# One fused kernel: the largest entry of w2 over all partitions, by DRAM and VectorE in place of a GpSimd reduction, with new order tables

## The chip, the cores and the metric

The kernel runs on one core of a Trainium2 chip. The metric is the device time of one execution in microseconds. The core has the engines TensorE (PE in the profile, PEld for its weight loads), VectorE (DVE), ScalarE (ACT), GpSimd (POOL) and SyncE (SP, which here only issues DMAs). Each engine runs its own list of instructions in order and waits on semaphores.

## The reference

A gated cross-attention followed by a gated sparse feed-forward layer (FFN), on 32 batches of 64 rows and 512 columns:

```python
n = layernorm(x)
q = einsum('oc,bcn->bon', Wq, n) + bq;  k, v = the same from ctx with Wk, Wv
att = softmax(einsum('bcn,bcm->bnm', q, k), axis=-1)          # 512 x 512 for each batch
x = x + tanh(g_xattn) * (gamma * einsum('bcm,bnm->bcn', v, att) + ctx)
f = layernorm(x)                                              # 2048 rows of 512
inter = f @ c1.T @ c2.T                                       # rank 16, 1792 columns
idx = the argmax of each block of 32 columns of inter         # 56 of 1792 are picked
h = relu(w1[idx] . f);  out = sum over idx of h * w2[idx]
x = x + tanh(g_ffn) * out
```

The kernel computes the FFN densely with a mask: all 1792 columns of f @ w1.T, with a large negative number added to those not picked, relu, and then a product with all of w2. To keep single precision, the operands of the big products are split into a high and a low half in fp16. For that w1 is scaled by a power of two row by row, and w2 by row times one power of two that is common to all of its rows. That common scale needs the largest scaled entry of w2 over all 128 partitions.

## The kernel before, in words

Two batches make a pair (128 rows on the partitions), of which there are 16; two pairs make a tile of 256 rows, of which there are 8. Attention runs by pair and the FFN by tile.

A pair's steps, each a small function on one engine with the pair's number (the names are used below): stats, power, xn, xn_high, xn_low (layernorm and its split); ctx_high, ctx_low (split of ctx); proj_q, proj_k, proj_v on PE with q_high, q_low, k_high, k_low, v_scale, v_high, v_low after them; then four times (p, i) energy (PE, L1040), energy_max (DVE, L867), energy_exp (ACT, L688), p_high (ACT, L699), p_low (DVE, L877), and the transposing DMAs turn_high and turn_low (SP, L483). recip, recip_out (SP, L495) and recip_in (SP, L502) take the softmax's reciprocals to DRAM (tensor spare) and back as a row on each partition. weigh_high and weigh_low (PE, L1057, L1067) multiply by v, normed (DVE, L889) scales, residual (POOL, L573) adds, and res_stats, res_sum, res_power, y, y_high, y_low and turn_x2 (SP, L509) make the transposed input of the FFN. rank (PE, L1079 to L1081), rank_high, rank_low (DVE, L909), then four times mask (PE, L1092) and pick (DVE, L920, L927), and turn_mask (SP, L516) make the mask.

A tile's steps on PE are up (L1107 adds the mask, L1110 to L1112 multiply by w1) and down (L1126 to L1128 multiply by w2); ACT's relu and DVE's h_low stand between, and store and send end it. up(0, 0, 0), the first of them, waits for the masks of pairs 0 and 1. down(0, 0, 0) waits for all of w2's split halves.

Before that, w1 and w2 are brought in 42 loads of 256 KB through six slots (load_weights): w1 once, for its scale (w1_sum, w1_scale), its split (w1_high, w1_low) and its transposing DMA (turn_w1), and w2 twice, first for its maxima (w2_sum on ACT) and then for its split (w2_high, w2_low). Between the two passes stands the common scale: w2_largest on DVE reduces to one number a partition (gmax column 0, L949), w2_all on POOL (L605) takes the maximum over the partitions with one partition_all_reduce, and w2_scale on DVE (L953 to L961) makes the powers of two.

The order of all steps on every engine is written out in tables: each step has a number (a beat), relative to its pair (PAIR_FIRST for pair 0, PAIR_SECOND for pair 1, PAIR_ITEMS for pairs 2 to 14, PAIR_LAST), its tile (TILE_FIRST, TILE_ITEMS, TILE_LAST) or to nothing (WEIGHT_ITEMS). plan() adds the offsets and sorts, and each engine takes its own steps from the sorted list. The beats set an order and no time: a step starts when its engine comes to it and its semaphores are there.

Of the kernel before, what the change touches and what calls it, by code (L numbers as in the profile page):

```python
# [44 lines left out]
PAIR_FIRST = [(-351.82, "power"), (-346.43, "ctx_high"), (-345.73, "stats"), (-338.18, "xn"),  # L45
              (-289.49, "stats_sum"), (-288.36, "ctx_low"), (-281.55, "proj_k"), (-237.64, "xn_high"),
              (-223.18, "z_ctx"), (-221.75, "xn_low"), (-194.81, "proj_q"), (-152.03, "q_high"),
              (-149.07, "k_high"), (-146.89, "q_low"), (-139.39, "k_low"), (-138.84, "proj_v"),
              (-119.13, "v_scale"), (-115.75, "z_add"), (-113.87, "energy", 0), (-100.75, "v_high"),
              (-96.96, "energy_max", 0), (-96.33, "v_low"), (-89.06, "energy_exp", 0), (-86.61, "energy", 1),  # L50
              (-85.02, "p_high", 0), (-77.56, "energy_max", 1), (-68.77, "energy", 2), (-66.08, "turn_v"),
              (-63.55, "p_low", 0), (-60.56, "energy_exp", 1), (-54.09, "turn_high", 0), (-50.91, "energy_max", 2),
              (-49.57, "p_high", 1), (-39.07, "turn_low", 0), (-38.16, "p_low", 1), (-26.5, "energy_exp", 2),
              (-22.55, "load"), (-14.76, "turn_low", 1), (-9.7, "energy", 3), (-7.95, "p_high", 2),
              (-6.31, "energy_max", 3), (-5.63, "energy_exp", 3), (-2.37, "turn_high", 1), (4.43, "recip"),
              (6.19, "p_high", 3), (8.24, "p_low", 2), (9.31, "turn_high", 2), (18.81, "recip_out"),
              (25.45, "turn_high", 3), (31.35, "weigh_high"), (32.41, "turn_low", 2), (34.56, "p_low", 3),
              (39.49, "recip_in"), (41.37, "turn_low", 3), (47.57, "weigh_low"), (63.64, "normed"),
              (72.46, "residual"), (73.28, "res_stats"), (73.33, "res_power"), (77.99, "y"), (78.07, "res_sum"),
              (78.11, "y_high"), (83.38, "y_low"), (87.37, "turn_x2"), (98.17, "rank"), (110.41, "rank_high"),  # L60
              (111.35, "rank_low"), (113.76, "mask", 0), (118.67, "pick", 0), (124.85, "mask", 1),
              (142.08, "pick", 1), (144.2, "mask", 2), (159.46, "pick", 2), (163.3, "mask", 3),
              (164.18, "pick", 3), (171.54, "turn_mask")]

PAIR_SECOND = [(-162.29, "stats"), (-162.12, "z_ctx"), (-159.21, "stats_sum"), (-150, "power"), (-92.22, "xn"),
               (-92.17, "ctx_high"), (-87.86, "xn_high"), (-86.9, "xn_low"), (-78.44, "proj_q"),
               (-72.58, "ctx_low"), (-70.57, "q_high"), (-69.92, "proj_k"), (-65.81, "z_add"), (-60.91, "q_low"),
               (-55.08, "proj_v"), (-47.4, "k_high"), (-43.45, "load"), (-38.42, "v_scale"), (-37.32, "k_low"),
               (-37.23, "v_high"), (-34.6, "energy", 0), (-33.49, "energy_max", 0), (-31.05, "energy_exp", 0),
               (-30.5, "v_low"), (-27.49, "p_high", 0), (-24.59, "energy", 1), (-24.37, "p_low", 0),  # L70
               (-24.07, "energy_max", 1), (-18.92, "turn_low", 0), (-17.73, "energy", 2),
               (-17.03, "energy_exp", 1), (-14.57, "energy_max", 2), (-11.91, "turn_high", 0),
               (-7.21, "energy_exp", 2), (-6.69, "p_high", 1), (-6.25, "energy", 3), (6.31, "turn_high", 1),
               (6.69, "p_high", 2), (6.8, "p_low", 1), (22.55, "energy_max", 3), (22.92, "turn_high", 2),
               (24.73, "energy_exp", 3), (25.52, "recip"), (33.83, "p_low", 2), (41.06, "turn_low", 1),
               (43.62, "recip_out"), (43.77, "turn_v"), (44.34, "p_high", 3), (45.07, "p_low", 3),
               (47.64, "turn_high", 3), (49.61, "turn_low", 2), (55.72, "turn_low", 3), (59.47, "weigh_high"),
               (60.84, "recip_in"), (63.81, "weigh_low"), (70.11, "normed"), (73.77, "residual"),
               (74.72, "res_stats"), (76.16, "res_sum"), (78.69, "res_power"), (79.11, "y_high"), (83.52, "y"),
               (85.8, "y_low"), (85.97, "turn_x2"), (90.85, "rank"), (91.1, "rank_high"), (94.3, "rank_low"),  # L80
               (95.05, "mask", 0), (97.21, "pick", 0), (97.6, "mask", 1), (98.02, "pick", 1), (98.17, "mask", 2),
               (102.6, "pick", 2), (107.7, "mask", 3), (108.62, "pick", 3), (111.48, "turn_mask")]

# [1099 lines left out]
```

## Time and profile before

| | us |
|---|---|
| median of 3 runs (lowest to highest) | 560.06 (559.32 to 561.68) |
| the profiled execution's own time | 560.13 |
| its span, first to last instruction | 558.0 |

| engine | busy us | share of the span |
|---|---|---|
| PE | 474.6 | 85% |
| DVE | 424.8 | 76% |
| ACT | 336.4 | 60% |
| POOL | 183.6 | 33% |

The shares are averages over two stages that differ. In the page's 40 slices PE is busy 1 to 5 tenths for the first eight slices, and 9 tenths or more from the tenth on; the granted clock of PE is between 5 and 9 tenths in the first nine slices and 9 (90% or more) after them. So the table of engines is to be read beside the table by stretch. The profiled execution's own time is 2.13 us above its span.

### The profile page before, as it was taken

Reading aid. Unit: us, or ns where it says so; the run is one execution under the profiler, and the core shown is the slowest. Engines: PE = TensorE matmul, PEld = TensorE weight load, DVE = VectorE, ACT = ScalarE, POOL = GpSimd, SP = SyncE. Lnnn points to the kernel's source line nnn. Section 1 sums busy time; section 2 is a strip of 40 time slices with the busy share of each in tenths; the row PEclk is TensorE's granted clock in tenths of the full one; section 3 lists DMA queues with packets and bytes.
Section 4 is the critical chain, followed back from the end, with each engine's and each line's share of the span. In section 5 each row is a group of like instructions: output and inputs, shape, how many; then the busy total and the mean of one; then the engine's idle time right before and its main releaser. Section 6 shows DMA issues by size and latency. Waiting matters only on the chain.

```text
span 558.0 us, 9301 instructions
## 1 busy us (share of the span) xinstructions
PE 474.6 (85%) x3140; PEld 297.5 (53%) x3140; DVE 424.8 (76%) x647; ACT 336.4 (60%) x624; POOL 183.6 (33%) x179
## 2 busy tenths in 40 slices
PE   2305535189999999999999999999999999999997
PEld 1202222137754776477647754775467546754863
DVE  2856568779989998988889889888979898834211
ACT  4878776658856676667666756675658575410110
POOL 5445251666751313131414141314141323020000
PEclk9965657559999999999999999999999999999999
DMA  7899799688967785777676847574949392921000
GB/s 241 215 195 219 183 252 189 140 189 209 172 143 151 158 144 129 154 140 142 126 157 122 161 118 165 122 160 115 150 78 184 94 153 76 168 73 37 20 1 38
DMA packets 220095, 79.27 MB, mean 142 GB/s; under 512 B 205584, under 2 KB 206224, under 8 KB 220048
## 3 DMA queue, kind: packets, MB, share of 16 engines
q1 hardware_dynamic: 220048, 78.68, 66.8%
q8 instruction: 25, 0.41, 0.3%
q14 instruction: 22, 0.18, 0.1%
HBM read 25.10 MB, written 4.26 MB: 53 GB/s over the span
## 4 chain that ended last, share of the span: by engine, by line
PE 61%; DVE 10%; DMA 8%; issue 6%; SPq 6%; ACT 5%; POOL 3%; DVEq 0%; POOLq 0%; ACTq 0%
PE psF L1126 8%; PE psF L1128 7%; PE psF L1127 7%; PE psF L1110 7%; PE psF L1111 6%; PE psF L1112 6%; PE psA L1057 4%; SPq L483 4%; PE ring L1040 3%; PE ring L1008 3%; DMA pt<-ph 3%; PE psM L1092 2%; DMA w1s<-w 2%; PE psF L1107 2%; PE psA L1067 2%
## 5 line engine op out<-in xcount | busy, mean ns | idle before, releaser
L1110 PE MATMUL psF<-x,w1s 128*128 128x256 f16 x448 | 122.3, 273 | 0.0
L1111 PE MATMUL psF<-x,w1s 128*128 128x256 f16 x448 | 122.1, 273 | 0.0
L1112 PE MATMUL psF<-x,w1s 128*128 128x256 f16 x448 | 122.1, 273 | 0.0
L688 ACT ACTIVATE pe<-ring,nmax 128x512 f32<-128x512 f32 x128 | 86.1, 679 | 17.2 <-DVE nmax L867 17.2
L1126 PE MATMUL psF<-w2h,hh 128*128 128x512 f16 x224 | 85.6, 382 | 0.9 <-DVE hl L973 0.9
L877 DVE SCALAR_TENSOR_TENSOR ph<-pe,ph 128x1024 f16<-128x1024 f32 x64 | 81.9, 1280 | 5.5 <-ACT ph L699 3.2
L867 DVE TENSOR_REDUCE nmax<-ring 128x2 f32<-128x1024 f32 x64 | 78.0, 1219 | 9.9 <-PE ring L1040 9.4
L1127 PE MATMUL psF<-w2h,hl 128*128 128x512 f16 x224 | 84.9, 379 | 0.0
L1128 PE MATMUL psF<-w2l,hh 128*128 128x512 f16 x224 | 84.9, 379 | 0.0
L699 ACT ACTIVATE ph<-pe 128x1024 f16<-128x1024 f32 x64 | 67.3, 1052 | 1.6 <-DMA pt<-ph 0.7
L747 ACT ACTIVATE hh<-psF 128x512 f16<-128x512 f32 x56 | 33.0, 590 | 57.7 <-PE psF L1112 57.5
L1040 PE MATMUL ring<-ks,qs 128*128 128x512 f32 x128 | 49.9, 476 | 12.1 <-ACT pe L688 8.9
L973 DVE SCALAR_TENSOR_TENSOR hl<-psF,hh 128x512 f16<-128x512 f32 x56 | 38.3, 684 | 26.1 <-ACT hh L747 26.1
L559 POOL TENSOR_TENSOR xs<-xn,xs 128x512 fp32r<-128x512 f32 x16 | 20.4, 1274 | 95.9 <-ACT xs L655 95.8
L1110 PEld LDWEIGHTS psF<-x,w1s 128*128 128x128 f16 x448 | 43.9, 98 | 11.4 <-issue 5.5
L573 POOL TENSOR_TENSOR res<-att,res 128x512 f32<-128x512 f32 x16 | 20.6, 1288 | 88.2 <-DVE att L889 88.2
L927 DVE TENSOR_TENSOR eq<-psM,bmax 128x496 fp8e4<-128x496 f32 x64 | 39.2, 613 | 10.4 <-DVE bmax L920 3.4
L1111 PEld LDWEIGHTS psF<-x,w1s 128*128 128x128 f16 x448 | 43.9, 98 | 5.5
L1112 PEld LDWEIGHTS psF<-x,w1s 128*128 128x128 f16 x448 | 43.8, 98 | 5.0
L920 DVE TENSOR_REDUCE bmax<-psM 128x16 f32<-128x512 f32 x64 | 39.4, 615 | 7.9 <-PE psM L1092 7.4
L1092 PE MATMUL psM<-c2s,ts 128*128 128x512 f32 x64 | 32.9, 514 | 11.6 <-DVE eq L927 9.4
L1126 PEld LDWEIGHTS psF<-w2h,hh 128*128 128x128 f16 x224 | 21.8, 97 | 35.5 <-issue 17.2
(118 smaller groups left out, 860.3 us busy)
## 6 DMA issues: line engine op xcount, KB each, us to landing
stage<-in_w SPq DMA_DIRECT2D x42, 256.0 KB, 3.2
ct<-in_ctx SPq DMA_DIRECT2D x16, 256.0 KB, 3.0
xt<-in_x SPq DMA_DIRECT2D x16, 256.0 KB, 2.9
rows<-spare SPq DMA_DIRECT2D x32, 128.0 KB, 2.9
out<-res SPq DMA_DIRECT2D x16, 256.0 KB, 3.0
pt<-ph SPq DMA_TRANSPOSE x128, 3.2
hl<-in_c SPq DMA_DIRECT2D x1, 896.0 KB, 5.0
hh<-in_c SPq DMA_DIRECT2D x1, 256.0 KB, 5.7
```

Of the source, the lines that this page charges most:

```text
L688: act(pe[:, n % ESLOTS, k, :], bank(7 * p + 3 + i)[:, k, :], ACT.Exp, bias=nmax[:, n % 4, k:k + 1], accum_out=ssum[:, p % 4, col:col + 1]) ...
L699: act(ph[:, n % HSLOTS, 0, :, :], pe[:, n % ESLOTS, :, :], ACT.Copy, scale=PSC).then_inc(s_phi, 1)
L867: eng.tensor_reduce(nmax[:, n % 4, :], bank(7 * p + 3 + i)[:, :, :], AX_X, ALU.max, negate=True).then_inc(s_emax, 1)
L877: eng.scalar_tensor_tensor(out=ph[:, n % HSLOTS, 1, :, :], in0=pe[:, n % ESLOTS, :, :], scalar=PSC, in1=ph[:, n % HSLOTS, 0, :, :], op0=AL ...
L1040: last = mm(bank(r)[:, k, :], qs[:, p % 2, b, n:n + P], ks[:, p % 2, b, :], start=True, stop=True)
L1092: mm(psM[:, 0:hi - lo], ts[:, :], c2s[:, lo:hi], start=True, stop=True).then_inc(s_mps, 1)
L1110: mm(o, w1s[:, 0, c, cols], xh, start=False, stop=False)
L1111: mm(o, w1s[:, 1, c, cols], xh, start=False, stop=False)
L1112: last = mm(o, w1s[:, 0, c, cols], xl, start=False, stop=(c == NC - 1))
L1126: mm(o, hh[:, u, cols], w2h[:, u, :], start=(u == 0), stop=False)
L1127: mm(o, hl[:, u, cols], w2h[:, u, :], start=False, stop=False)
L1128: last = mm(o, hh[:, u, cols], w2l[:, u, :], start=False, stop=(u == NU - 1))
```

## The change

It does three things. w2_all leaves POOL and becomes a DMA of the 128 numbers of gmax column 0 to a DRAM tensor gspare; a new step w2_back, a second DMA, brings them back as a row of 128 on each partition (tile every); both are issued by SP, and w2_back waits for w2_all to land. w2_scale on DVE waits for w2_back, takes the maximum of the 128 with one more instruction, and goes on as before. c1_scale gets a wait of its own for the second group of small loads, since it now stands ahead of more_casts. And all order tables are new.

```diff
+        every = sb("every", [P, P], F32)
+        gspare = nc.dram_tensor("gspare", (P, 1), F32, kind="Internal").ap()
+        s_gout, s_gin = sem("gout"), sem("gin")
...
         @block.sync
+            def w2_all():
+                eng.wait_ge(s_gc, 2)
+                eng.dma_start(gspare, gmax[:, 0:1]).then_inc(s_gout, 16)
+
+            def w2_back():
+                eng.wait_ge(s_gout, 16)
+                eng.dma_start(every[:, :], gspare.rearrange("p o -> (p o)").partition_broadcast(P)).then_inc(s_gin, 16)
...
         @block.gpsimd
-            def w2_all():
-
-                eng.wait_ge(s_gc, 2)
-                eng.partition_all_reduce(gmax[:, 1:2], gmax[:, 0:1], P, RMAX).then_inc(s_gall, 1)
-                eng.wait_ge(s_gall, 1)
...
         @block.vector
             def c1_scale():
+                eng.wait_ge(s_more, 16 * NMORE)
...
             def w2_scale():
-                eng.wait_ge(s_gall, 1)
+                eng.wait_ge(s_gin, 16)
+                eng.tensor_reduce(gmax[:, 1:2], every[:, :], AX_X, ALU.max).then_inc(s_gc, 1)
+                eng.wait_ge(s_gc, 3)
                 eng.tensor_scalar(gmax[:, 0:1], gmax[:, 1:2], 1e-30, None, ALU.max).then_inc(s_gc, 1)
-                eng.wait_ge(s_gc, 3)
+                eng.wait_ge(s_gc, 4)
```

The order that the tables give, sorted by hand from the diff, at the places that the prediction speaks of. PE's list up to up(0, 0, 0) holds the same 42 steps in both, little moved.

```
DVE, pair 0's end
 before: energy_max 1 0, v_low 1, p_low 1 0, energy_max 1 1, w1_low 12, energy_max 1 2, normed 0
 after:  energy_max 1 0, v_low 1, c2_low, w1_low 10, energy_max 1 1, w1_scale 12, normed 0,
         res_stats 0, res_sum 0, p_low 1 0, energy_max 1 2
ACT, pair 1's last p_high
 before: energy_exp 1 3, xn 2, w2_sum 7, xn_high 2, w2_sum 8, rank_high 0, w2_sum 9, k_high 2,
         z_ctx 2, q_high 2, w2_sum 10, p_high 1 3
 after:  energy_exp 1 3, rank_high 0, p_high 1 3, xn 2, ...
PE, pair 1's product
 before: proj_q 2, proj_v 2, energy 2 0, mask 0 1, weigh_high 1, weigh_low 1
 after:  proj_q 2, weigh_high 1, proj_v 2, mask 0 1, energy 2 0, weigh_low 1
DVE, normed(1)
 before: v_scale 2, w2_largest, v_low 2, pick 0 1, energy_max 2 0, stats 3, normed 1
 after:  v_scale 2, normed 1, pick 0 1, res_stats 1, res_sum 1, pick 0 2, v_low 2, energy_max 2 0,
         w2_largest, energy_max 2 1
POOL
 before: z_add 2, w2_all, ctx_low 3, residual 1, power 3, res_power 1, y_low 1
 after:  z_add 2, residual 1, res_power 1, y_low 1, power 3, ctx_low 3
ACT, y of pair 1
 before: ..., y_high 1, y 1                  after: w2_sum 12, y 1, w2_sum 13, y_high 1
SP
 before: load_weights 31, turn_high 2 0, turn_low 2 0, turn_high 2 1, turn_x2 1
 after:  turn_v 2, w2_all, turn_x2 1, turn_high 2 0, w2_back, load_weights 30, turn_low 2 0
DVE, the masks of pair 1
 before: rank_low 1, w2_low 0, pick 1 0, pick 1 1, p_low 2 3, pick 1 2, k_low 3, pick 1 3
 after:  rank_low 1, energy_max 2 3, w2_scale, pick 1 0, p_low 2 2, recip 2, pick 1 1, p_low 2 3,
         pick 1 2, k_low 3, pick 1 3, w2_low 0
SP, the masks
 before: turn_mask 0, ..., load_weights 34 (waits for w2_low 0), turn_mask 1
 after:  turn_mask 0, load_weights 34 (waits for w2_low 0), turn_mask 1
PE in the tile loop, an odd pair's rank
 before: rank 9, down, energy 10 3, down, mask 9 0
 after:  rank 9, energy 10 3, down, mask 9 0
```

## Rows read from the trace of the kernel before

**Rows 1.** By stretch: length, engines' busy us (count), granted clock, DMA share, GB/s.
```profile
0.00:126.45 126.45, 51.80 (x194) 26.69 (x194) 84.16 (x148) 87.12 (x174) 61.88 (x55) 0.68 0.86 203
126.45:160.00 33.55, 31.56 (x255) 23.70 (x255) 31.70 (x52) 25.89 (x47) 23.05 (x19) 1.00 0.87 186
160.00:400.00 240.00, 240.00 (x1650) 150.42 (x1648) 215.65 (x313) 163.39 (x295) 72.18 (x79) 1.00 0.70 141
400.00:558.00 158.00, 151.24 (x1045) 96.69 (x1043) 93.33 (x138) 60.04 (x109) 26.45 (x27) 1.00 0.44 86
```

**Rows 2.** Order of PE in time: start, length, line, operation, idle before.
```profile
59.70 1.92 PE L1067 MATMUL psA<-pt,vt 128*64 128x512 f16 x8 [1.31 <-DMA pt<-ph]
...
126.45 0.28 PE L1107 MATMUL psF<-eqt,tieb 128*128 128x256 fp8e4 x1
...
277.17 0.38 PE L1126 MATMUL psF<-w2h,hh 128*128 128x512 f16 x1
...
277.82 0.22 PE L1079 MATMUL psM<-x,c1h 128*128 128x128 f16 x1
...
280.06 0.58 PE L1092 MATMUL psM<-c2s,ts 128*128 128x512 f32 x1
```

**Rows 3.** Chain that ended last, in time: start us, length us, what.
```profile
94.97 1.15 DVE att L889
...
96.19 2.89 issue
...
100.44 1.26 POOL res L573
```

**Rows 4.** Order of POOL in time around the reduction over partitions.
```profile
90.65 0.38 POOL L605 PARTITION_ALL_REDUCE gmax<-gmax  x1 [5.45 <-DVE gmax L949]
99.09 1.27 POOL L553 TENSOR_TENSOR cs<-ct,cs 128x512 fp32r<-128x512 f32 x1 [8.06 <-issue]
```

**Rows 5.** Order of ACT in time, pair 1's last exponentials and its p_high.
```profile
75.89 0.67 ACT L688 ACTIVATE pe<-ring,nmax 128x512 f32<-128x512 f32 x1
...
85.70 1.04 ACT L699 ACTIVATE ph<-pe 128x1024 f16<-128x1024 f32 x1
```

**Rows 6.** Order of SP's issues in time, pair 1.
```profile
81.60 0.44 SPq L495 DMA_DIRECT2D spare<-rec  x1
...
90.86 1.18 SPq L502 DMA_DIRECT2D rows<-spare  x2
...
107.86 1.23 SPq L509 DMA_TRANSPOSE x<-yh  x1
...
122.59 1.24 SPq L516 DMA_TRANSPOSE eqt<-eq  x1
```

**Rows 7.** Order of DVE in time: normed(0), the maximum, w2_scale first and last.
```profile
66.56 1.11 DVE L889 SCALAR_TENSOR_TENSOR att<-psA,vsc,rows 128x512 f32<-128x512 f32 x1
...
90.20 0.17 DVE L949 TENSOR_REDUCE gmax<-w2q 128x1 f32<-128x14 f32 x1
...
97.47 0.14 DVE L953 TENSOR_SCALAR gmax<-gmax 128x1 f32<-128x1 f32 x1
...
98.23 0.21 DVE L961 TENSOR_SCALAR ffn_scale<-tanhs,gexp 128x1 f32<-128x1 f32 x1
```

**Rows 8.** DMA issues of the page: count, KB each, median us to landing.
```profile
rows<-spare SPq DMA_DIRECT2D x32, 128.0 KB, 2.9
...
spare<-rec SPq DMA_DIRECT2D x16, 4.0 KB, 2.8
```

**Rows 9.** Groups by line on DVE: busy us, mean ns, idle before.
```profile
L877 DVE SCALAR_TENSOR_TENSOR ph<-pe,ph 128x1024 f16<-128x1024 f32 x64 | 81.9, 1280 | 5.5 <-ACT ph L699 3.2 <-DMA pt<-ph 1.1
...
L867 DVE TENSOR_REDUCE nmax<-ring 128x2 f32<-128x1024 f32 x64 | 78.0, 1219 | 9.9 <-PE ring L1040 9.4
...
L967 DVE SCALAR_TENSOR_TENSOR w2l<-stage,w2scale,w2h 128x512 f16<-128x512 f32 x7 | 5.7, 817 | 0.0
...
L801 DVE TENSOR_REDUCE rmax<-hh 128x1 f32<-128x512 f32 x1 | 0.7, 681 | 0.0
```

More of the change, by code:

```diff
@@ L42 @@
 RES = 6
[L45 to L82, printed above, removed]
@@ new lines @@
+PAIR_LAST = [(-89.62, "load"), (-67.91, "stats"), (-57.35, "ctx_high"), (-50.33, "stats_sum"), (-49.92, "power"),
+             (-24.41, "ctx_low"), (-22.04, "xn"), (-21.9, "xn_high"), (-17.69, "proj_k"), (-13.62, "k_high"),
+             (-10.09, "xn_low"), (-8.16, "proj_q"), (-6.42, "q_high"), (-3.05, "k_low"), (-2.19, "q_low"),
+             (1.56, "energy", 0), (2.19, "energy_max", 0), (4.11, "energy_exp", 0), (5.15, "proj_v"),
+             (8.69, "v_scale"), (10.21, "v_high"), (25.69, "z_ctx"), (26.85, "p_high", 0), (27.54, "v_low"),
+             (28.99, "energy", 1), (32.96, "energy_max", 1), (34.39, "energy", 2), (34.51, "turn_high", 0),
+             (37.8, "energy_max", 2), (38.52, "z_add"), (39.09, "energy_exp", 1), (42.43, "p_low", 0),
+             (43.13, "turn_v"), (43.78, "p_high", 1), (48.44, "energy_exp", 2), (49.98, "turn_low", 0),
+             (50.45, "p_low", 1), (52.64, "energy", 3), (53.77, "p_high", 2), (54.27, "energy_max", 3),
+             (58.46, "turn_high", 1), (59.41, "turn_high", 2), (61.87, "turn_low", 1), (62.85, "energy_exp", 3),
+             (67.6, "recip"), (68.22, "p_high", 3), (69.7, "turn_high", 3), (70.2, "recip_out"),
+             (72.13, "p_low", 2), (74.75, "turn_low", 2), (80.76, "p_low", 3), (81.72, "turn_low", 3),
+             (82.66, "recip_in"), (84.64, "weigh_high"), (90.54, "weigh_low"), (92.04, "normed"),
+             (104.65, "residual"), (115.74, "res_power"), (120.25, "res_stats"), (123.44, "y_high"), (124.06, "y"),
+             (125.97, "res_sum"), (154.33, "y_low"), (157.79, "turn_x2"), (160.2, "rank"), (165.83, "rank_high"),
+             (166.88, "rank_low"), (168.69, "mask", 0), (171.74, "pick", 0), (174.07, "mask", 1),
+             (182.03, "pick", 1), (184.64, "mask", 2), (194.83, "pick", 2), (204.78, "mask", 3),
+             (230.08, "pick", 3), (293.79, "turn_mask")]
@@ L321, in build @@
         s_w1t = [sem(f"w1t{i}") for i in range(WSLOTS)]
-        s_gc, s_gall, s_w2hi, s_w2sc, s_w2mx, s_w2lo, s_w2lp = (
-            sem(n) for n in ("gchain", "gall", "w2hi", "w2sc", "w2mx", "w2lo", "w2lp"))
+        s_gc, s_w2hi, s_w2sc, s_w2mx, s_w2lo, s_w2lp = (
+            sem(n) for n in ("gchain", "w2hi", "w2sc", "w2mx", "w2lo", "w2lp"))
         s_bn, s_pow, s_nmr, s_xn, s_xhi, s_xlo, s_chi, s_clo, s_zc, s_z = (
@@ L525, in _ @@
                   "turn_high": turn_high, "turn_low": turn_low, "recip_out": recip_out, "recip_in": recip_in,
-                  "turn_x2": turn_x2, "turn_mask": turn_mask, "send": send})
+                  "turn_x2": turn_x2, "w2_all": w2_all, "w2_back": w2_back, "turn_mask": turn_mask, "send": send})
             for k in range(RES):
@@ L617, in _ @@
             walk({"power": power, "ctx_low": ctx_low, "xn_low": xn_low, "z_add": z_add, "residual": residual, "res_power": res_power,
-                  "y_low": y_low, "w1_low": w1_low, "w2_all": w2_all, "w2_low": w2_low})
+                  "y_low": y_low, "w1_low": w1_low, "w2_low": w2_low})
         @block.scalar
@@ L741, in w2_high @@
                 eng.wait_ge(s_w[n % SLOTS], 16 * (n // SLOTS + 1))
-                eng.wait_ge(s_gc, 7)
+                eng.wait_ge(s_gc, 8)
                 act(w2h[:, u, :], stage[:, n % SLOTS, :], ACT.Copy, scale=w2scale[:, u:u + 1]).then_inc(s_w2hi, 1)
```

189 lines of the change are left out of this document (102 added, 87 removed), and 109 rows, old and new, of tables (TILE_FIRST, TILE_ITEMS, TILE_LAST, WEIGHT_ITEMS).

## The prediction

> **What bounds the kernel now.** I read the table by stretch first. From 160 to 400 us PE is busy all 240.00 us at a granted clock of 1.00, while DVE has 215.65; from 400 to the end PE has 151.24 of 158, and from 126.45 to 160 it has 31.56 of 33.55. Before 126.45 it has 51.80 of 126.45 at a mean clock of 0.68 [rows 1]. The instruction at 126.45 is the first FFN product, up(0, 0, 0) [rows 2]. So the program has a fill of 126.45 us, limited by a chain over all engines, and a loop of 431.55 us limited by PE, of which PE is idle only 2.0 + 0 + 6.8 = 8.8 us. The diff adds no PE work and moves almost none across up(0, 0, 0). The question is therefore when up(0, 0, 0) starts, and whether the loop stays full.
>
> The chain of waits, read next, shows where the fill loses time that the change touches: normed(1) starts at 94.97, then 2.89 us under "issue", then ctx_low(3), and residual(1) only at 100.44 [rows 3]. POOL's own order explains it: partition_all_reduce has a record of 0.38 us at 90.65, but the next instruction comes at 99.09 after 8.06 us under "issue" [rows 4]. The engine was thus held from 90.65 to 99.09, 8.4 us for one number a partition, and residual(1), two places behind it, waited for it.
>
> **The change part by part.** The profiled execution took 560.13 us on a span of 558.0, 2.13 around it; the median of the runs is 560.06, so sums made on the profile hold for it.
>
> *Removed: the POOL reduction.* normed(1) ends at 94.97 + 1.14 = 96.11, residual(1) starts at 100.44: 4.33 us late. In the new order residual(1) follows z_add(2) directly and ctx_low(3) stands behind y_low(1), so it starts about 0.1 after normed(1). All that follows it to up(0, 0, 0) is on the chain: gain 4.2 us. Bounds: 0 if something else holds POOL, 4.33 as above. I take 4.2, since the new list puts nothing else before it.
>
> *Moved: pair 0's and pair 1's attention ahead of weight work.* normed(0) starts at 66.56 [rows 7], but its product weigh_low(0) was done at 59.70 + 1.92 = 61.6 [rows 2]; before it on DVE stood energy_max(1, 2), which had to wait for energy_exp. The new list has normed(0) ahead of p_low(1, 0) and energy_max(1, 2): up to 66.56 - 61.6 = 4.9 us earlier. p_high(1, 3) runs at 85.70 although its exponentials ended at about 76.7 [rows 5]; in the new list only rank_high(0) stands between. recip_out(1) and recip_in(1) at 81.60 and 90.86 [rows 6] then need not wait for it, and the limit becomes weigh_low(1) behind proj_v(2) on PE. normed(1) gains between 0 (the early pairs hang on a DMA that is as late as before) and 85.70 - 76.7 = 9.0. Following the new lists with the durations of the old trace I come to 89 against 94.97: 6.0 us, which lies near the row of normed(0) (4.9) and is what I take. The first 45 us gain nothing: c1_scale now waits for its load ahead of w1_low(0), and ACT has more w1 steps ahead of pair 0's exponentials.
>
> From residual(1) to turn_x2(1) the old trace needs 107.86 - 100.44 = 7.4 us [rows 3, 6], and the steps between are the same. So turn_x2(1) would be issued 4.2 + 6.0 = 10.2 earlier, at 97.7.
>
> *Added: the round trip through DRAM.* Two DMAs of SP, with the neighbours spare<-rec (4.0 KB out, 2.8 us) and rows<-spare (128 KB to partitions, 2.9 us) [rows 8]. In the new order the maximum waits on ACT behind y(1), since w2_sum(13) stands between y(1) and y_high(1). With y(1) ending near 94.9, some 2.8 ahead of turn_x2(1), w2_sum(13) 0.8 later, energy_max(2, 0) and w2_largest on DVE, gmax is there at about 96.6 (before: 90.20 [rows 7]). w2_all lands 2.8 later at 99.4; w2_back stands behind turn_high(2, 0) on SP, is issued at about 100.3 and lands at 103.2. Behind w2_all on SP wait turn_x2(1) and pair 2's transposes, but y_low(1) ends near 97.8, after w2_all is gone, so that wait is covered; without that cover turn_x2(1) would be late by as much as gmax is. DVE reaches w2_scale at about 105.0, behind energy_max(2, 3): 1.8 us of slack. Should the maximum come later, pick(1, 0) and all behind it on DVE wait, us for us.
>
> w2_scale itself took 97.47 to 98.44, 0.97 us [rows 7]. The new maximum over 128x128 lies between the reduction of 128x14 at 0.17 [rows 7] and that of 128x512 at 0.68 [rows 9]; I take 0.28, a quarter of the way: 1.25 together.
>
> On POOL the maximum held the engine for 8.4 us [rows 4]; the two landings that replace it are 2.8 and 2.9 [rows 8], 5.7 with no compute engine held. The Trainium skill, "GPSIMD Engine Reference", section "4.1 Engine selection", speaks against the change: it names GpSimd, not VectorE, for a reduction along the partitions. By that rule the swap gains nothing and the sum would be that of rival 4; by the rows it is as below, and the rows do not bear the rule out for one number a partition.
>
> *Given back: DVE's list before pick(1, 3).* From turn_x2(1) to up(0, 0, 0) the old trace needs 126.45 - 107.86 = 18.6 us. In the new list DVE has between rank_low(1) and pick(1, 3) also energy_max(2, 3) (1.22), w2_scale (1.25) and p_low(2, 2) (1.28), and no w2_low(0) (0.82) [rows 9]: 2.9 more. load_weights(34) stands on SP ahead of turn_mask(1) and waits for w2_low(0), now behind pick(1, 3): 0.8 more. recip(2) and the hand-overs between steps I estimate at 0.3, two of the 0.14 to 0.21 us operations of rows 7. Together 4.0. It is the first pair's lead turned into other work that has to be done anyway; bounds 0 (DVE waits for the masks in any case) to 4.0 plus any lateness of the maximum.
>
> So up(0, 0, 0) starts at 97.7 + 18.6 + 4.0 = 120.3, that is 6.2 earlier. Of such a lead I expect to lose 1.5: DMAs land late under load (the share of the 16 DMA engines is 0.86 already in the fill [rows 1], and it gets shorter with the same bytes), bounds 0 and 4.
>
> *The loop.* PE's order in it changes a little, and there DVE at 215.65 of 240 has 10% to spare [rows 1]. The tightest place I find: an odd pair's rank starts at 277.82 and its mask at 280.06, with two down steps of 0.65 (277.17 to 277.82) and an energy between them [rows 2]; the new list has one down step, 1.6 us, about what rank, rank_high and rank_low need. Elsewhere masks and weigh steps move 2 to 4 places earlier with their producers on DVE. down(0, 0, 0) waits for w2's halves: w2_scale ends 8 us later than before, but up(0) takes some 30 us from its start and w2's last low halves stand at about the same places against pair 4's steps. I take the loop's idle time as unchanged, 8.8 us, bounds -4 and +9.
>
> Sum: -4.2 - 6.0 + 4.0 + 1.5 + 0 = -4.7; 560.13 - 4.7 = 555.4 us.
>
> **The rivals.**
> 1. *No change.* The lead of the early pairs does not arise, or the maximum comes late: what speaks for it is that gmax stands behind y(1) on ACT, that two DMAs follow in series, and that the mask of pair 1 stands behind it on DVE. Beyond its 1.8 us of slack each us costs one. With the maximum 6.5 us late (4.7 beyond the slack) the time is 560.1. Against it: landings of 2.8 and 2.9 are medians of 16 and 32 issues in a loaded machine.
> 2. *A larger gain.* The four microseconds given back on DVE are hidden by waits for the masks, or the loop's idle shrinks: 555.4 - 4.0 = 551.4, at most 549.5.
> 3. *Slower: the loop opens a gap.* Place: PE between rank and the first mask of an odd pair, once a tile, seven tiles with attention beside them. Price: if ACT or DVE is in another step when rank ends (p_low is 1.28, energy_max 1.22), PE waits up to 1.3 to 2 us each time. The gain of 4.7 is gone from 0.7 us a tile on; at 1.3 a tile the time is 555.4 + 9.1 = 564.5. For it: PE's cover there falls by 0.65. Against it: in the old trace PE never waited there, and h_low moves behind rank_low.
> 4. *The reduction's removal is not what counts* and the new tables alone carry the difference: without the 4.2 the time is 559.6, within rival 1.
>
> **How the numbers follow.** A measurement of this kernel tells about 0.5% (2.8 us) from no change: faster is below 557.3, slower above 562.9. The forecast has 0.48 (552 to 557.2), the larger gain 0.14, no change with rivals 1 and 4 together 0.22, slower 0.16. Faster is 0.62, same 0.22, slower 0.16. The range from 549.5 to 563 leaves out about 0.05 below and 0.15 above.
>
> **What would show it.** Right: up(0, 0, 0) near 121 to 122 with PE full behind it; POOL's residual(1) straight after normed(1), with no hole of 8 us; normed(1) near 89 to 91; the row of gspare landing before DVE comes to w2_scale. Wrong: DVE idle before w2_scale on a DMA; a PE idle sum beyond 12 us after up(0, 0, 0); normed(0) still after 65; w2's halves late for down(0, 0, 0).

## The result, and the profile after

The changed kernel takes 565.01 us (median of 6 runs, 564.14 to 565.67), the kernel before 559.73 on the same chip (6 runs): ratio 1.0085, 95% interval 1.006 to 1.011. It is slower by about 4.8 us where 4.7 us less were forecast, and it lies above the range's upper end of 563.0. The profiled execution took 564.92 us on a span of 562.8.

By stretch, to be held against [rows 1] (columns as there), with the cut at the first FFN product:

```profile
0.00:131.42 131.42, 53.49 (x194) 27.02 (x195) 88.76 (x152) 88.34 (x175) 58.35 (x53) 0.78 0.82 195
131.42:165.00 33.58, 31.15 (x253) 23.16 (x253) 32.52 (x44) 24.03 (x44) 25.68 (x20) 1.00 0.85 190
165.00:405.00 240.00, 238.92 (x1641) 149.68 (x1640) 213.26 (x316) 163.24 (x298) 84.58 (x81) 1.00 0.70 140
405.00:562.80 157.80, 153.05 (x1056) 97.66 (x1053) 94.93 (x139) 60.99 (x110) 25.65 (x27) 1.00 0.43 87
```

up(0, 0, 0) starts at 131.42 instead of 126.45 [rows 2], and from there to the end it is 562.8 - 131.42 = 431.4 us, as before (431.55). PE is idle for 8.3 us in it (8.8 before). The loss is all in the fill, and the loop is not touched. (Of the first eight of the 40 slices named under the time before, PE's busy tenths are 0 to 5 and not 1 to 5, and the last slice of all has 7; nothing here rests on that.)

The rows that answer [rows 4], [rows 3] and [rows 7], POOL's order in time first, then DVE's (start, length, line, operation, idle before):

```profile
91.99 1.26 POOL L585 TENSOR_TENSOR res<-att,res 128x512 f32<-128x512 f32 x1 [10.78 <-DVE att L896]
```

```profile
90.70 1.12 DVE L896 SCALAR_TENSOR_TENSOR att<-psA,vsc,rows 128x512 f32<-128x512 f32 x1 [0.56 <-PE psA L1076]
...
98.06 0.17 DVE L956 TENSOR_REDUCE gmax<-w2q 128x1 f32<-128x14 f32 x1
...
109.66 0.35 DVE L916 SCALAR_TENSOR_TENSOR ts<-psM,rinv,ts 128x128 fp32r<-128x128 f32 x1 [3.56 <-ACT ts L725]
...
113.10 0.29 DVE L960 TENSOR_REDUCE gmax<-every 128x1 f32<-128x128 f32 x1 [1.66 <-DMA every<-gspare]
```

The hole on POOL is gone: residual(1) follows normed(1) at once and starts 8.45 us earlier than in [rows 3]. The maximum is there at 98.2, 1.6 us behind the forecast. But w2_scale starts only at 113.10, on a DMA. Its wait for that DMA is 1.66 us; DVE came to it only at 111.44, because rank_low(1) (the row at 109.66) had waited 3.56 us for ACT's rank_high(1), which needs turn_x2(1). SP's issues in time, against [rows 6]:

```profile
98.25 0.34 SPq L510 DMA_DIRECT2D gspare<-gmax  x1
99.61 1.24 SPq L521 DMA_TRANSPOSE x<-yh  x1
100.95 1.25 SPq L487 DMA_TRANSPOSE pt<-ph  x1
107.52 0.33 SPq L514 DMA_DIRECT2D every<-gspare  x1
...
108.42 5.33 SPq L487 DMA_TRANSPOSE pt<-ph  x2
```

From 102.2 to 107.52 SP issues nothing. Its longest wait of these microseconds (what waits, for what, total, times, longest):

```profile
SPq L514 <- DMA gspare<-gmax: 5.3, 1, 5.3
```

This is w2_back waiting for the write to land. load_weights(30) and turn_low(2, 0) stand behind it on SP; turn_low(2, 0) goes out at 108.42, in e3_none (below, without the trip) at 102.79.

What the DMAs of 95 to 112 us took from issue to landing (the moment at which their semaphore tells that all has arrived; count, KB, us), against [rows 8]:

```profile
every<-gspare SPq DMA_DIRECT2D x1, 64.0 KB, 5.6
...
gspare<-gmax SPq DMA_DIRECT2D x1, 0.5 KB, 9.2
x<-yh SPq DMA_TRANSPOSE x1, 8.1
```

turn_x2(1) is issued 8.25 us earlier than before (99.61 against 107.86 [rows 6]) and lands at 107.7, where it took 2.72 before (107.86 to the product at 110.6). The 512 bytes of the maximum take 9.2 us to land. The chain of waits (start, length, what) runs through these transfers:

```profile
99.61 8.10 DMA x<-yh
...
109.76 5.99 DMA pt<-ph
```

Nor was there too much to move. In this stretch of 1 us (columns of [rows 1]) the 16 DMA engines stand still, while the write, turn_x2(1) and the transpose issued at 100.95 have not landed:

```profile
105.00:106.00 1.00, 0.00 (x0) 0.00 (x0) 1.00 (x1) 0.00 (x0) 0.01 (x1) 0.50 0.00 0
```

So the question is what keeps idle DMA engines from finishing 512 bytes, and how much of the 4.8 us it explains.

### The profile page after: what moved, and what is told of

The parts are those of the page before. It is cut to its first block, busy times and chain, and to the rows that moved or that the text cites. A ratio compares the mean times of both kernels' runs of the same rounds, so it can differ in the third digit from the quotient of the medians.

```text
span 562.8 us, 9297 instructions
## 1 busy us (share of the span) xinstructions
PE 476.6 (85%) x3140; PEld 297.5 (53%) x3140; DVE 429.5 (76%) x648; ACT 336.6 (60%) x624; POOL 194.3 (35%) x178
## 4 chain that ended last, share of the span: by engine, by line
PE 60%; DVE 8%; DMA 5%; issue 4%; ACT 2%; SPq 2%; POOL 1%; DVEq 0%; ACTq 0%; POOLq 0%
PE psF L1135 7%; PE psF L1137 7%; PE psF L1136 7%; PE psF L1119 7%; PE psF L1121 7%; PE psF L1120 7%; PE psA L1066 4%; PE ring L1049 3%; PE ring L1017 3%; DMA pt<-ph 2%; PE psF L1116 2%; PE psA L1076 2%; PE psM L1101 2%; DVE ph L884 1%; DMA x<-yh 1%
## 5 line engine op out<-in xcount | busy, mean ns | idle before, releaser
L884 DVE SCALAR_TENSOR_TENSOR ph<-pe,ph 128x1024 f16<-128x1024 f32 x64 | 84.3, 1318 | 13.8 <-ACT ph L705 12.9
L571 POOL TENSOR_TENSOR xs<-xn,xs 128x512 fp32r<-128x512 f32 x16 | 24.7, 1545 | 78.6 <-ACT xs L661 78.5
```

Source lines behind the costliest of these rows:

```text
L884: eng.scalar_tensor_tensor(out=ph[:, n % HSLOTS, 1, :, :], in0=pe[:, n % ESLOTS, :, :], scalar=PSC, in1=ph[:, n % HSLOTS, 0, :, :], op0=AL ...
```

## Experiments

Theories at the start: **A**, the write of 128 pieces of 4 bytes is slow and holds what is queued behind it; **B**, anything issued at that place of SP's queue lands late; **C**, the new order tables are worse by themselves. All timed runs, each ratio against the kernel before on the same chip (which read 558.5 to 560.7 us from one group of runs to the next, so ratios are compared, not times). "First" is the start of up(0, 0, 0) in the profiled execution, one for each kernel. e4, e5, e11 and e12 ran once each, for their landings.

| kernel | us | ratio | 95% interval | first |
|---|---|---|---|---|
| before | 559.73 | 1 | | 126.45 |
| changed | 565.01 | 1.0085 | 1.006 to 1.011 | 131.42 |
| e1_pool | 562.39 | 1.0040 | 1.0020 to 1.0061 | 128.5 |
| e2_wide | 559.21 | 0.9974 | 0.9954 to 0.9994 | 124.24 |
| e3_none | 557.25 | 0.9944 | 0.9927 to 0.9962 | 124.15 |
| e6_late | 557.76 | 0.9983 | 0.9965 to 1.0000 | 123.12 |
| e7_write_only | 560.23 | 1.0034 | 1.0014 to 1.0055 | 127.0 |
| e8_old_order | 559.65 | 1.0012 | 0.9993 to 1.0031 | 129.1 |
| e9_act_queue | 560.07 | 1.0031 | 1.0010 to 1.0052 | 126.8 |
| e10_masks | 557.36 | 0.9966 | 0.9949 to 0.9983 | 123.1 |

### e3_none: no trip at all

```diff
-                eng.wait_ge(s_gin, 16)
-                eng.tensor_reduce(gmax[:, 1:2], every[:, :], AX_X, ALU.max).then_inc(s_gc, 1)
+                eng.wait_ge(s_gc, 2)
+                eng.tensor_reduce(gmax[:, 1:2], w2q[:, :], AX_X, ALU.max).then_inc(s_gc, 1)
```
(w2_all and w2_back are not called.)

> The changed kernel without the trip through DRAM: each partition goes on with its own maximum (the common maximum over the partitions is left out of the computation). Theory A: turn_x2(1) lands about 2.8 us after its issue, total 554 to 557 us, the floor for any way of taking the common maximum with these tables. Theory B: turn_x2(1) lands about 8 us after its issue all the same, total 562 to 566. Theory C: 562 to 566 with turn_x2(1) on time.

Measured: turn_x2(1) is issued at 99.48 and lands 2.7 us later, the first product comes at 124.15, the ratio is 0.9944. B and C fall: at the same place of the queue, with the same tables, the transpose is on time and the kernel beats the one before. The trip as written costs 1.0085 - 0.9944 = 1.4%, some 7.9 us.

### e2_wide: the same trip in pieces of 16 bytes

```diff
-        gspare = nc.dram_tensor("gspare", (P, 1), F32, kind="Internal").ap()
+        gspare = nc.dram_tensor("gspare", (P, 4), F32, kind="Internal").ap()
-                eng.tensor_reduce(gmax[:, 0:1], w2q[:, :], AX_X, ALU.max).then_inc(s_gc, 1)
+                eng.tensor_reduce(gfour[:, :], w2q[:, :].unsqueeze(1).broadcast_to([P, 4, NU]), AX_X, ALU.max).then_inc(s_gc, 1)
-                eng.dma_start(gspare, gmax[:, 0:1]).then_inc(s_gout, 16)
+                eng.dma_start(gspare, gfour[:, :]).then_inc(s_gout, 16)
```
(gfour is [P, 4], every [P, 4 * P].)

> The changed kernel with each partition's maximum written four times over, so in pieces of 16 bytes (as the reciprocals' write has them, 2.4 to 2.9 us), and the row of 512 values read back on each partition (256 KB instead of 64 KB). Theory A: the write lands in 2.5 to 4 us instead of 9.2, turn_x2(1) in about 3 instead of 8.1, the row is there near 105.5, total 555 to 559 us. Theory B: write and turn_x2(1) still land about 9 and 8 us after issue, total 563 to 566. Theory C: both land on time and the total stays at 563 to 566.

DMA issues of 95 to 112 us in e2_wide:

```profile
every<-gspare SPq DMA_DIRECT2D x1, 256.0 KB, 4.0
...
gspare<-gfour SPq DMA_DIRECT2D x1, 2.0 KB, 1.5
x<-yh SPq DMA_TRANSPOSE x1, 3.2
```

Four times the bytes land in 1.5 us instead of 9.2, and the transpose behind them in 3.2 instead of 8.1. The read back is of 256 KB instead of 64 and yet quicker (4.0 against 5.6). The first product comes at 124.24, as without any trip, and the time falls by 1.1% against the changed kernel, below the kernel before. A stands; what it is about the 4-byte pieces is for e4, e5 and e12. (The version without the trip is still 0.30% faster by its number.)

### e1_pool: the reduction back on POOL, with the new tables

```diff
+                eng.partition_all_reduce(gmax[:, 1:2], gmax[:, 0:1], P, RMAX).then_inc(s_gall, 1)
-                (210.6, "w2_largest"), (214.45, "w2_all"), (223.68, "w2_back"),
+                (210.6, "w2_largest"), (219.5, "w2_all"), (223.68, "w2_back"),
```
(w2_all stands on POOL, behind y_low(1); w2_back is not called; DVE takes the result over as it is.)

> The changed kernel's order tables with the maximum taken on POOL again (one partition reduction right behind y_low(1), no DRAM trip). Theory A (the write of 128 pieces of 4 bytes completes late and holds what is queued behind it on SP): turn_x2(1) lands about 2.8 us after its issue at 99.6 instead of 8.1 us after, w2_scale starts near 108 instead of 113.1, the first FFN product near 126 instead of 131.4, total 555 to 558 us. Theory B (whatever is issued at that spot of SP's queue lands late, since a load and a transpose stand ahead of it): turn_x2(1) still lands about 8 us after its issue, total 563 to 566. Theory C (the new order tables are worse by themselves): total 563 to 566 with turn_x2(1) on time.

The transpose is on time, as A had it (2.7 us), and C falls again. But the time is not 555 to 558: the ratio is 1.0040. POOL's order shows where it goes:

```profile
99.05 1.15 POOL L602 TENSOR_TENSOR yh<-y,yh 128x512 f16<-128x512 f32 x1 [2.77 <-ACT yh L723]
105.85 0.38 POOL L616 PARTITION_ALL_REDUCE gmax<-gmax  x1 [5.65 <-issue]
114.05 0.59 POOL L555 TENSOR_TENSOR rstd<-rstd,half 128x1 f32<-128x1 f32 x1 [7.82 <-issue]
```

From the end of y_low(1) at 100.20 to 114.05 POOL shows nothing but this reduction, 13.9 us round a record of 0.38, although the maxima of the partitions were there at 99.0. DVE goes on with the result at 107.18, so the maximum itself isn't late; POOL's next step is. power(3) starts at 114.05 (100.97 in e3_none), and the chain of waits runs from it over ACT (xn(3), p_high), POOL's xn_low(3) and PE's next projection to pair 2's attention, behind which the first product stands on PE. With the same tables, this costs 0.96% more than no reduction (e3_none) and 0.66% more than the trip in 16-byte pieces.

### e4_doses: the write by itself, in the loop and in its tail

```diff
+                    eng.dma_start(drams[n][:, 0:w], sc[:, 0:w], allow_slow_non_contiguous=True).then_inc(s_extra, 16)
```
(nine extra steps on SP's list; w is 1 or 4 words, drams[n] has 1, 4, 16 or 128 words a row.)

> The changed kernel with nine further small DMAs from SP in the loop and its tail, to measure landings by themselves: writes of 128 pieces of 4 bytes into one 512-byte stretch (ahead of turn_x2(12); alone near 468 us; alone near 519 us), of 128 pieces of 16 bytes (ahead of turn_x2(10); alone near 494 us), of 128 pieces of 4 bytes that lie 64 bytes apart (near 500 us) and 512 bytes apart (near 513 us), a read of 512 bytes of an input onto each of 128 partitions (near 505 us), and such a read of the stretch just written. Theory A: every packed 4-byte write lands 8 to 10 us after its issue wherever it stands and turn_x2(12) behind it about 8 us after its own, the 16-byte writes land in 2.5 to 3.5 us and leave turn_x2(10) at about 3; the spaced writes tell whether it is the small piece (8 to 10 us) or the neighbourhood of the pieces (2.5 to 4 us). Theory B: all writes land in 2 to 4 us, since the queue there holds no load. For the reads: if the read back is slow by itself, both land 5 to 6 us after issue, otherwise about 3.

Landings in e4_doses: the two doses with the turn_x2 behind each (from the windows around them), and the two spaced writes:

```profile
dose_a<-sc SPq DMA_DIRECT2D x1, 0.5 KB, 9.3
x<-yh SPq DMA_TRANSPOSE x1, 8.7
...
dose_b<-sc SPq DMA_DIRECT2D x1, 2.0 KB, 1.9
x<-yh SPq DMA_TRANSPOSE x1, 2.8
...
far_a<-sc SPq DMA_DIRECT2D x1, 0.5 KB, 1.9
far_b<-sc SPq DMA_DIRECT2D x1, 0.5 KB, 1.8
```

The first pair is the packed 4-byte write, the second the 16-byte one: the effect is repeated 300 us later in the loop, where the queue holds no weight load. The other packed writes took 11.3 (alone near 470), 7.5 (near 523) and 8.0 (the kernel's own). far_a and far_b are also 128 pieces of 4 bytes, but 64 and 512 bytes apart: 1.9 and 1.8. So it isn't the small piece, it is small pieces side by side. As for the reads, the stretch just written took 5.2 us to read onto 128 partitions, an input 3.4.

### e5_tail and e12_groups: how many side by side

```diff
+                eng.dma_start(dst, sc[0:parts, 0:w], allow_slow_non_contiguous=True).then_inc(s_extra, 16)
+                done += 16
+                eng.wait_ge(s_extra, done)
```
(e5_tail, behind the last store; e12_groups does the same with 128 pieces in groups.)

> The changed kernel with 15 small DMAs behind its last store, each issued when the one before it has landed, so that nothing else moves: packed 4-byte pieces from 128 (three times), 64, 32 and 16 partitions; 128 packed pieces of 8 and of 16 bytes; 128 pieces of 4 bytes that lie 8, 16, 32 and 64 bytes apart; the broadcast read of the stretch written last and of an input; one row of 512 bytes from one partition. If the late landing comes from many pieces that share one small stretch of DRAM: the packed 128 land 7 to 10 us after issue, 64, 32 and 16 pieces each in less (near 5, 3.5 and 2.5, if the time goes with the number of pieces that share a stretch), and the spaced ones fall toward 2 us as the spacing grows; 8- and 16-byte pieces lie between. If it comes from the piece's 4 bytes alone, all eleven with 4-byte pieces land late, the spaced ones too (against the 1.8 and 1.9 us that two spaced writes took before). The row in one piece lands in 2 us.

Each DMA is issued when the one before has landed, so the step from one start to the next is a landing. SP's issues in e5_tail (start, length):

```profile
564.93 0.33 SPq L555 DMA_DIRECT2D one_b<-sc  x1
573.51 0.47 SPq L555 DMA_DIRECT2D n_lxiv<-sc  x1
581.36 0.34 SPq L555 DMA_DIRECT2D n_xxxii<-sc  x1
585.37 0.31 SPq L555 DMA_DIRECT2D n_xvi<-sc  x1
587.84 0.34 SPq L555 DMA_DIRECT2D two<-sc  x1
```

128 packed pieces (each right beside the next) took 8.6 us (7.0 and 7.2 the other times), 64 pieces 7.9 where about 5 was expected, 32 pieces 4.0, 16 pieces 2.5. By the same steps, 128 pieces of 8 bytes took 3.8 and of 16 bytes 2.1; 4-byte pieces 8, 16, 32 and 64 bytes apart 2.8, 1.7, 1.4 and 1.4. It grows with the number of neighbours up to 64 pieces (256 bytes) and not beyond. The fresh stretch was read in 4.8, the input in 3.0.

> The changed kernel with ten writes of 128 pieces of 4 bytes behind its last store, each when the one before has landed, that differ only in how many pieces lie next to each other: 128 in a row (first and last); 2 groups of 64, 4 of 32 and 8 of 16, with the groups touching (so again 128 in a row) or starting 1024 bytes apart, and for 32 and 16 also 256 bytes apart. Theory S (the time is set by how many pieces share one stretch of about 256 bytes, as 16, 32, 64 and 128 pieces in a row took 2.5, 4.0, 7.9 and 7.0 to 8.6 us): touching groups take 7 to 9 us whatever the division; two of 64 apart 7 to 8; four of 32 apart about 4, eight of 16 apart about 2.5, and the same at 256 bytes as at 1024. Rival (the time goes with the number of 4-byte pieces of the whole write that have a neighbour): all take 7 to 9 us, apart or not. Rival 2 (it is the number of source partitions): 4 groups of 32 and 8 of 16 are as fast touching as apart.

Landings in e12_groups, always 128 pieces of 4 bytes:

```profile
half_apart<-att SPq DMA_DIRECT2D x1, 0.5 KB, 7.8
quarter_close<-att SPq DMA_DIRECT2D x1, 0.5 KB, 7.0
quarter_mid<-att SPq DMA_DIRECT2D x1, 0.5 KB, 3.9
...
eighth_close<-att SPq DMA_DIRECT2D x1, 0.5 KB, 7.9
eighth_mid<-att SPq DMA_DIRECT2D x1, 0.5 KB, 1.4
```

Touching groups of 32 or 16 (close) take 7.0 and 7.9 like one row of 128; the same groups 256 bytes apart (mid) take 3.9 and 1.4, 1024 bytes apart 5.0 and 2.0; two groups of 64 apart still 7.8. Both rivals fall, and theory S holds for pieces that touch. The times of those fit pieces that are written one after the other within a stretch of about 256 bytes, at roughly 0.1 us each (an estimate: (7.9 - 1.4) / 64), while different stretches go side by side. Two results do not fit a mere count in 256 bytes: 4-byte pieces 8 and 16 bytes apart also lie 32 and 16 to such a stretch, and took 2.8 and 1.7 where touching ones took 4.0 and 2.5; and four groups of 32 took 5.0 at 1024 bytes against 3.9 at 256. So grouping decides, which is shown; what the memory does is an inference and not settled.

### e7_write_only: is it the write or the late row?

```diff
-                  "turn_x2": turn_x2, "w2_all": w2_all, "w2_back": w2_back, "turn_mask": turn_mask, "send": send})
+                  "turn_x2": turn_x2, "w2_all": w2_all, "turn_mask": turn_mask, "send": send})
```
(and w2_scale as in e3_none.)

> The changed kernel with the 4-byte write left in its place on SP's queue and nobody waiting for it: the read back is left out and each partition goes on with its own maximum (the common maximum is left out of the computation). Theory A1 (the write harms by holding what is queued behind it): turn_x2(1) still lands about 8 us after its issue, near 107.5, and the total is 561 to 564 us, most of the way from 557 (no trip) to 565 (changed kernel). Theory A2 (the harm is the late row and w2_scale behind it, 113.1): turn_x2(1) late all the same, but the total is 557 to 559.

The write landed in 7.9 us, turn_x2(1) behind it in 7.3. Nobody waits for the write until the kernel's end, yet the ratio is 1.0034, 0.90% above no trip (each ratio is good to 0.2%), out of 1.41% for the whole trip; by the first product it is 2.9 of 7.3 us. The hold alone thus costs between two fifths and two thirds of the loss. In the same microseconds SP needs 7.17 us to issue two transposes of pair 2 (2.61 in e3_none):

```profile
102.16 7.17 SPq L487 DMA_TRANSPOSE pt<-ph  x2
```

The rest comes with the read back and the waits for it. A1 is the nearer one: with the ratio on 559.7 us the total is 561.6, in its range.

### e9_act_queue and e11_tail: its own queue, or all?

```diff
-                (214.45, "w2_all"), (223.68, "w2_back"),
+                (205.3, "w2_all"), (256, "w2_back"),
-            walk({"setup": setup, "ctx_high": ctx_high,
+            walk({"setup": setup, "w2_all": w2_all, "ctx_high": ctx_high,
```
(e9_act_queue, on ScalarE's list; w2_scale at 262 and w2_high(0) at 261.5.)

> The changed kernel with the packed 4-byte write issued from ScalarE's DMA queue (behind y_high(1), near 98) instead of SP's, the read back on SP behind the loads 31 and 32 (near 106.5), and w2_scale and w2_high(0) in their later places. Theory Q (the write holds only what is queued behind it on its own queue): turn_x2(1) lands 2.7 to 3.2 us after its issue, the write itself still takes 7 to 9 us, the row comes near 111, the first FFN product near 123 to 125, total 0 to 0.4% below the kernel before. Theory D (the write holds the DMA engines whatever queue it comes from): turn_x2(1) lands 7 to 8 us after its issue, the first product near 127 or later, total 0.3 to 0.8% above the kernel before.

DMA issues of 95 to 115 us in e9_act_queue, the write now ScalarE's:

```profile
gspare<-gmax ACTq DMA_DIRECT2D x1, 0.5 KB, 8.3
x<-yh SPq DMA_TRANSPOSE x1, 7.6
```

Theory Q falls: the transpose on SP, with no packed write in its queue, lands as late as ever, and the first product comes at 126.8, as in e7_write_only (127.0). The ratio of 1.0031 is at the lower end of theory D's range, and below the changed kernel's 1.0085: the two intervals do not meet. The whole trip is still there, and w2_scale runs even later than in the changed kernel (116.23 against 113.10), but behind two of pair 1's picks, and w2_back no longer stands ahead of turn_low(2, 0). So what the changed kernel loses beyond the hold goes with the places of w2_back and w2_scale in the order and not with the late row by itself; which of the two weighs more, no run separates.

> The changed kernel with small groups of DMAs behind its last store, each group when the one before has landed: a load of 256 KB alone; one behind a 4-byte write with pieces 64 bytes apart; one behind a packed 4-byte write on the same queue (SP); one on SP while a packed write from ScalarE's queue is under way. Then broadcast reads of an input, of the packed stretch (twice) and of a stretch written in 16-byte pieces (twice). Theory Q: the load takes 2.5 to 3.5 us alone, behind the spaced write and beside the write of the other queue, and 7 to 9 us behind the packed write of its own queue. Theory D: 7 to 9 us in both cases with a packed write. For the reads: if it is the recent writing that made a read take 4.8 us instead of 3.0, the second read of the same stretch takes about 3 again; if it is how the stretch was written, the stretch in 16-byte pieces is read in 3 at once; if neither, all reads of a written stretch take 4 to 5 us.

SP's issues in e11_tail, at the times when a group begins and when its load has landed:

```profile
560.86 0.34 SPq L556 DMA_DIRECT2D stage<-in_w  x1
563.22 0.33 SPq L324 DMA_DIRECT2D apart_a<-sc  x1
...
566.81 0.43 SPq L563 DMA_DIRECT2D stage<-in_w  x1
577.39 0.32 SPq L324 DMA_DIRECT2D apart_b<-sc  x1
...
579.15 0.43 SPq L569 DMA_DIRECT2D stage<-in_w  x1
590.29 0.33 SPq L572 DMA_DIRECT2D dst_a<-in_bq  x1
```

A load of 256 KB alone lands in 2.4 us; behind a packed write of its own queue in 10.6; beside a packed write that ScalarE issued at 578.79, 11.1. Behind a spaced write it took 2.9. So 512 packed bytes hold up a transfer issued while they are under way, from either of the two queues tried. The hold is a slowing and no full stop: behind the write of its own queue the load's bytes arrive spread over 567 to 577 us, at 0 to 51 GB/s in each microsecond. The Trainium skill, "DMA: Bandwidth & Descriptors", section "Issuing engines are not separate DMA queues", says that DMAs of all issuing engines run on the same 16 DMA engines; these two runs agree with it. The reads in this run: an input 3.0, the packed stretch 2.8 twice, 6 us and more after its write had landed, the 16-byte stretch 3.2 (median of two). The slow reads of 4.8 to 5.6 us came right behind a packed write (in e9_act_queue, some 4.5 us behind it, the read took 3.3); what delays them was not settled.

### e8_old_order: the new trip in the old order

```diff
-                (133.97, "w2_all"),
+                (137.25, "w2_all"), (147.6, "w2_back"),
-                (149.04, "w2_scale"),
+                (153, "w2_scale"),
-                (155.19, "w2_high", 0),
+                (159.9, "w2_high", 0),
```
(the tables of before, the 16-byte trip of e2_wide.)

> The order tables of the kernel before with the trip through DRAM in 16-byte pieces, the write issued right behind recip_in(1), the read back behind turn_v(2), w2_scale behind res_sum(1), w2_high(0) behind y(1). Theory: POOL's hole of 8.06 us before ctx_low at 99.09 goes, residual(1) runs near 96.5 instead of 100.44, turn_x2(1) is issued near 104 instead of 107.86, and the total falls by about 4 us to 556 to 557.5 (the first term of the sum on record, by itself). Rival: what the residual gains, DVE and SP give back before pick(1,3): total 559.5 to 561.5, as before.

The rival: ratio 1.0012. The profiled execution took 562.23 us against a median of 559.65, so only the order is read from it, on POOL and on SP:

```profile
98.04 1.26 POOL L584 TENSOR_TENSOR res<-att,res 128x512 f32<-128x512 f32 x1 [6.24 <-DVE mv L833]
```

```profile
99.99 9.82 SPq L486 DMA_TRANSPOSE pt<-ph  x3
109.90 1.29 SPq L520 DMA_TRANSPOSE x<-yh  x1
```

residual(1) runs 2.4 us earlier than in [rows 3] and y_low(1) is over at 104.57, but turn_x2(1) goes out at 109.90: in the old order three transposes of pair 2 stand ahead of it on SP. In this order the reduction's removal is worth nothing that the interval (0.9993 to 1.0031) would show. That SP's order is the reason is read from this one execution.

### e6_late and e10_masks: what sets the first product now

```diff
-                (239.49, "w2_scale"),
+                (262, "w2_scale"),
-                (253.37, "w2_high", 0),
+                (261.5, "w2_high", 0),
```
(e6_late, on e2_wide; e10_masks also puts load_weights 33 and 34 at 280.6 and 280.65, behind both turn_masks.)

> The 16-byte version with w2_scale's seven DVE instructions moved behind p_low(2,3), and ScalarE's w2_high(0) behind z_ctx(3). Theory: in the 16-byte version the first FFN product (124.24) follows the attention of pair 2 on PE, which waits until 117.28 for that pair's last transposes, and these follow DVE; w2_scale's 1.7 us (106.55 to 108.27) then stand on the path: the first product comes at 122.5 to 123, total 1 to 2 us below the 16-byte version, 557 to 558.5 us where that takes 559.2. Rival: SP's row of transposes (1.3 us each) or the later w2_high sets the end: no change, or 1 us more.

> The version with 16-byte pieces and the later w2_scale, with both turn_mask transposes ahead of the weight loads 33 and 34 on SP. Theory: in that version turn_mask(1) goes out only at 119.53, behind load 34 at 119.14, which waits for a free slot, while pick(1,3) is over near 116; ahead of the loads it goes out near 117.5, and the first FFN product then follows the attention of pair 2 and four products of pair 3 on PE directly: 122.7 to 123.0 instead of 123.12, total 0 to 0.4 us less. Rival: the two loads, some 1.3 us later, hold w2_high and the down products later: no gain, or up to 1 us more.

PE's order in e2_wide, which e6_late set out from:

```profile
117.28 3.62 PE L1066 MATMUL psA<-pt,vt 128*64 128x512 f16 x16 [1.69 <-DMA pt<-ph]
...
124.24 0.27 PE L1116 MATMUL psF<-eqt,tieb 128*128 128x256 fp8e4 x1 [0.86 <-issue]
```

PE waits 1.69 us for pair 2's last transposes, and then once more, 0.86 us, right ahead of the first product. That second wait is for the masks of pair 1. It is plainest without the trip, in e3_none, on SP and on PE:

```profile
119.12 0.58 SPq L453 DMA_DIRECT2D stage<-in_w  x1
119.75 1.24 SPq L528 DMA_TRANSPOSE eqt<-eq  x1
```

```profile
124.15 0.27 PE L1116 MATMUL psF<-eqt,tieb 128*128 128x256 fp8e4 x1 [1.80 <-issue]
```

turn_mask(1) is issued at 119.75, behind load_weights(34), and lands 4.2 us later, at 123.95; PE had nothing left to do from 122.35. In e2_wide, e6_late and the changed kernel, too, the first product follows this landing within 0.2 us. So two paths end close together, pair 2's attention and pair 1's masks, and the masks end last, by 0.4 us (e6_late) to 1.8 us; in the changed kernel by 1.0. With w2_scale's 1.7 us out of DVE's way, the attention starts at 115.93 and the first product at 123.12, 1.1 us earlier, near the 122.5 to 123 expected. The time expected with it did not come: e6_late (0.9983) cannot be told from e2_wide (0.9974). In its profiled execution 433.4 us follow the first product (431.1 in e3_none, 433.1 in e2_wide), so the lead is partly lost behind it; where was not followed up. e10_masks leaves the first product at 123.1, now without a wait for the masks, and has 0.9966, again within the intervals of both; its profiled execution took 560.52 us against a median of 557.36, so its 123.1 says little. By its number it is the best of the versions that keep the common maximum, faster than the kernel before by 0.34% (0.17 to 0.51) and than the changed one by some 1.2%.

## Why the prediction was wrong

**The step that failed** is "Added: the round trip through DRAM". It took the landings of spare<-rec (2.8) and rows<-spare (2.9) [rows 8] for the two new DMAs. They took 9.2 and 5.6 us, and with the maximum 1.6 us behind the forecast the row was there at 113.1 instead of 103.2: 9.9 us late against 1.8 us of slack. The neighbour was the wrong one: spare<-rec writes pieces of 16 bytes, and e2_wide, which gives the trip such pieces (and four times the bytes), shows that they land sooner than forecast (1.5 us). What that row does not show is a piece of 4 bytes beside others. Nor is its median a bound for the fill: the spare<-rec of pair 1, issued at 81.60 [rows 6], took 5.5 us. The prediction gave these landings no upper end.

**The second half of that failure** is the sentence that the wait of turn_x2(1) behind w2_all is covered. The issue was covered: turn_x2(1) went out 1.4 us behind the write. The landing was not, 8.1 us instead of 2.7, and e9_act_queue and e11_tail show that ScalarE's queue would not have helped. e7_write_only puts a price on this alone.

**A wait that has no term in the sum** is that of w2_back on SP. The prediction has it behind turn_high(2, 0) and asks what waits on DVE for its row, but not what waits on SP behind it: SP stood for 5.3 us with pair 2's transposes behind. In e2_wide, with a write of 1.5 us, w2_back is issued at 101.26 without any wait.

**The sum without that step** was nearly right. e3_none, the changed kernel without the trip, gains 0.56% or 3.1 us where 4.7 were forecast, and its first product comes at 124.15 where 120.3 and 1.5 of loss make 121.8. Of the 2.4 us between them, 1.8 are in turn_x2(1), issued at 99.48 and not 97.7: normed(0) came 5.6 us earlier (60.98), more than the 4.9 forecast, but normed(1) only 3.9 (91.06) and not 6.0. The other 0.6 lie behind it: 24.7 us from turn_x2(1) to the first product against 18.6 + 4.0 + 1.5. The place held as well as the size: in e3_none the masks behind load_weights(34) end last. What the sum did not have is that pair 2's attention ends close behind, 1.8 us before them, so that a gain on the masks alone is worth no more than that.

**POOL**: right. residual(1) follows normed(1) directly, and the price of the reduction shows again in e1_pool. But the 4.2 us are no term that stands alone (e8_old_order). On the rule of the Trainium skill weighed there ("GPSIMD Engine Reference", "4.1 Engine selection"), the runs with the new tables go against it for one number a partition: 1.0040 with POOL, 0.9974 with a DRAM trip in 16-byte pieces. In the old tables the two are alike (1.0012 with the trip). With the packed 4-byte trip POOL would have been the better choice (1.0085).

**The maximum on DVE**: 0.29 us against 0.28. **The loop**: unchanged, 431.4 us, so rival 3 (a gap between rank and mask) did not happen; the slower side was reached in another way. Rival 1 named the right place ("the maximum comes late", two DMAs in series) but not the mechanism. By its own arithmetic 8.1 us beyond the slack make 555.4 + 8.1 = 563.5, near the 565.0 measured, but that nearness is luck: DVE waited for the row for only 1.66 us, and in e9_act_queue w2_scale came 3.1 us later still and the first product 4.6 us earlier. Rival 4 was half right: the old tables gain nothing from the swap, but the new ones with the reduction lose.

## What to carry to other kernels

A landing time is borrowed only from a DMA whose pieces have the same size and lie as close together, not from one with similar bytes; for one word a partition, spend the bytes and write 16 a piece. Before a small DMA is put into a busy stretch, ask what it can hold besides its own waiter: here it held up the transfers issued while it was under way, and moving it to another queue did not help those. A step that waits on a queue of DMAs holds all that stands behind it, so it goes behind what others need. An engine freed in one place need not pay: in the old order the same swap gained nothing.
